# First loads over two queues with a later context transpose, and a cross attention softmax in two halves

### What does this kernel compute?

```python
kv_c = kv @ w_kv_comp
q_nope = (qc @ w_q_up).reshape(b, lq, H, HD)
q_rope = _rope((qc @ w_q_rope).reshape(b, lq, H, R), jnp.arange(lq)[None, :, None])
scores = (jnp.einsum('bqhd,bkhd->bhqk', q_nope, k_nope) + jnp.einsum('bqhr,bkr->bhqk', q_rope, k_rope)) * scale
good = (k_idx <= q_seg) & (k_idx >= q_seg - LOOKBACK)      # three keys to a query
attn = jax.nn.softmax(jnp.where(good[:, None, :, :], scores, neg), axis=-1)
out = jnp.einsum('bhqk,bkhd->bqhd', attn, v).reshape(b, lq, H * HD)
return out @ w_out
```

### What was edited?

At the start, ScalarE's queue loads the identity and the first 512 columns of the small tile, and the first attention's weights move up to second place on SyncE's queue. TensorE waits for the two small loads alone. The transposes of the context and their copies move into the first attention, behind its third pair of heads. In layer 1's cross attention the softmax is done for tiles 0 to 3, then their values, then the softmax and values of tiles 4 to 7. TensorE transposes by tile and projects each tile one step behind; ScalarE does the second half's exponentials after the copy of tile 0.

```diff
 # first attention
+        def context():
+            ...
+            pe.wait_ge(g_ready, 2)
+            for t in range(TILES):
+                nc.tensor.transpose(PS[:, 2 + t // 4, (t % 4) * 128:(t % 4 + 1) * 128], c.CTX[:, t, :], c.ident).then_inc(ctx_psum, 1)
...
             values(p)
+            if p == 2:
+                context()
...
 # layer 1's cross attention, TensorE
+        def transposed(t):
+            pe.wait_ge(ov_ready, t + 1)
+            pe.wait_ge(part_ready, t + 1)
+            if t >= 4:
+                pe.wait_ge(ot_ready, t - 3)
             for i in range(4):
...
+                out, chunk = PS[:, t % 4, 128 * i:128 * i + 128], slice(128 * i, 128 * i + 128)
+                nc.tensor.matmul(out, OV[:, t, chunk], c.ident, start=True, stop=False)
+                last = nc.tensor.matmul(out, VP[:, t, chunk], c.ident, start=False, stop=True)
+            last.then_inc(ot_psum, 1)
...
+        for t in range(TILES):
+            transposed(t)
+            if t >= 1:
+                projected(t - 1)
+        projected(TILES - 1)
 # ScalarE
+        exponentials(0)
+        for t in range(TILES):
+            if t == 1:
+                exponentials(1)
+            if t == 4:
+                act.wait_ge(out_psum, 1)
+            act.wait_ge(ot_psum, t + 1)
+            nc.scalar.copy(OTc[:, :, 128 * (t % 4):128 * (t % 4) + 128], PS[:, t % 4, :].rearrange("p (i t) -> p i t", i=4)).then_inc(ot_ready, 1)
 # VectorE
+        dve.wait_ge(summed, WINDOW * TILES)
+        for half in range(HALVES):
+            softmax(half)
+            for t in range(4 * half, 4 * half + 4):
+                values(t)
...
 # setup
         sp.dma_start(c.X, ins["x"].rearrange("(t p) d -> p t d", p=128)).then_inc(c.x_loaded, 16)
-        sp.dma_start(c.const_tile, ins["consts"]).then_inc(c.consts_loaded, 16)
+        sp.dma_start(c.weights["l0_attn"], ins["w_l0_attn"]).then_inc(c.loaded["l0_attn"], 16)
+        sp.dma_start(c.const_tile[:, 128:], ins["consts"][:, 128:]).then_inc(c.consts_loaded, 16)
...
     def tensor(pe, own):
-        pe.wait_ge(c.consts_loaded, 16)
-        pe.wait_ge(c.ctx_loaded, 16)
-        pe.wait_ge(c.small_loaded, 16)
+        pe.wait_ge(c.masks_loaded, 16)
+        pe.wait_ge(c.ident_loaded, 16)
         pe.wait_ge(c.sem("fills"), 2)
-        for t in range(TILES):
-            nc.tensor.transpose(c.PS[:, 2 + t // 4, (t % 4) * 128:(t % 4 + 1) * 128], c.CTX[:, t, :], c.ident).then_inc(ctx_psum, 1)
-        pe.wait_ge(ctx_ready, 2)
 
     def scalar(act, own):
...
+        act.dma_start(c.ident, ins["consts"][:, 0:128]).then_inc(c.ident_loaded, 16)
+        act.dma_start(c.small_tile[:, 0:512], ins["small"].bitcast(BF16)[:, 0:512]).then_inc(c.masks_loaded, 16)
```

More of the change, by code:

```diff
@@ L273, in l0_attn @@
     out_psum = c.sem("l0_attn_out_psum")
+    ctx_psum, ctx_ready = c.sem("ctx_psum"), c.sem("ctx_ready")
     PAIRS = 16
@@ L329, in transposed_back @@
             if b == 0:
-                pe.wait_ge(g_ready, 2)
+                pe.wait_ge(ctx_ready, 2)
             if b >= 2:
@@ L337, in transposed_back @@
             last.then_inc(y_back, 1)
+        def context():
+            pe.wait_ge(c.consts_loaded, 16)
+            pe.wait_ge(c.ctx_loaded, 16)
+            pe.wait_ge(c.small_loaded, 16)
+            pe.wait_ge(g_ready, 2)
+            for t in range(TILES):
+                nc.tensor.transpose(PS[:, 2 + t // 4, (t % 4) * 128:(t % 4 + 1) * 128], c.CTX[:, t, :], c.ident).then_inc(ctx_psum, 1)
         scores(0)
@@ L435, in scalar @@
             nc.scalar.activation(G[:, 512 * half:512 * half + 512], PS[:, 2 + half, :], ACT.Silu).then_inc(g_ready, 1)
+        for half in range(HALVES):
+            act.wait_ge(ctx_psum, 4 * half + 4)
+            nc.scalar.copy(c.CTXT[:, 512 * half:512 * half + 512], PS[:, 2 + half, :]).then_inc(ctx_ready, 1)
         for b in range(B):
@@ L1777, in tensor, with projected @@
             queries(t)
-        for half in range(HALVES):
-            for i in range(4):
[L1780 to L1797, removed]
+        def transposed(t):
[3 more added lines that the diff above has]
+                pe.wait_ge(ot_ready, t - 3)
+            for i in range(4):
+                out, chunk = PS[:, t % 4, 128 * i:128 * i + 128], slice(128 * i, 128 * i + 128)
+                nc.tensor.matmul(out, OV[:, t, chunk], c.ident, start=True, stop=False)
+                last = nc.tensor.matmul(out, VP[:, t, chunk], c.ident, start=False, stop=True)
+            last.then_inc(ot_psum, 1)
+        def projected(t):
+            pe.wait_ge(ot_ready, t + 1)
+            for i in range(4):
+                last = nc.tensor.matmul(PS[:, 6 + t // 4, 128 * (t % 4):128 * (t % 4) + 128], OTc[:, i, 128 * (t % 4):128 * (t % 4) + 128],
+                                        W2[:, i, :], start=i == 0, stop=i == 3)
+            if t % 4 == 3:
+                last.then_inc(out_psum, 1)
+        for t in range(TILES):
[3 more added lines that the diff above has]
+        projected(TILES - 1)
     def scalar(act, own):
@@ L1820, in scalar, with exponentials @@
             nc.scalar.copy(Q[:, t % 2, :, 64:96], PS[:, 3 * (t % 2) + 2, :].rearrange("p (h e) -> p h e", h=16)).then_inc(q_ready, 1)
[L1821 to L1828, removed]
+        def exponentials(half):
+            act.wait_ge(exp_ready, half + 1)
+            sc = SC[:, 4 * half:4 * half + 4]
+            nc.scalar.activation(sc, sc, ACT.Exp, scale=SCALE).then_inc(exp_done, 1)
+        exponentials(0)
[6 more added lines that the diff above has]
+            nc.scalar.copy(OTc[:, :, 128 * (t % 4):128 * (t % 4) + 128], PS[:, t % 4, :].rearrange("p (i t) -> p i t", i=4)).then_inc(ot_ready, 1)
     def vector(dve, own):
@@ L1905, in vector, with softmax, values @@
             sums(t)
[L1907 to L1925, removed]
-        for t in range(TILES):
+        def softmax(half):
+            tiles = slice(4 * half, 4 * half + 4)
+            sc, m, d = SC[:, tiles], mx[:, tiles], den[:, tiles]
+            dve.wait_ge(summed, WINDOW * 4 * (half + 1))
+            own.settle()
+            own(nc.vector.tensor_tensor(sc, sc, bcast(VM[:, tiles], 3, 16), ALU.add))
+            own.settle()
+            own(nc.vector.tensor_tensor(m, sc[:, :, 0, :], sc[:, :, 1, :], ALU.max))
+            own.settle()
+            own(nc.vector.tensor_tensor(m, m, sc[:, :, 2, :], ALU.max))
+            own.settle()
+            nc.vector.tensor_tensor(sc, sc, bcast(m, 2, WINDOW), ALU.subtract).then_inc(exp_ready, 1)
+            dve.wait_ge(exp_done, half + 1)
+            own(nc.vector.tensor_tensor(d, sc[:, :, 0, :], sc[:, :, 1, :], ALU.add))
+            own.settle()
+            own(nc.vector.tensor_tensor(d, d, sc[:, :, 2, :], ALU.add))
+            own.settle()
+            own(nc.vector.reciprocal(d, d))
+            own.settle()
+            nc.vector.tensor_tensor(sc[:, :, 2, :], sc[:, :, 2, :], d, ALU.mult).then_inc(probs_ready, 1)
+            own(nc.vector.tensor_tensor(probs[:, tiles], sc[:, :, 0:2, :], bcast(d, 2, 2), ALU.mult))
+            own.settle()
+        def values(t):
             ov = OV[:, t, :].rearrange("p (h e) -> p h e", e=KD)
@@ L1947, in gpsimd @@
                 nc.gpsimd.tensor_tensor(PR[:, j - 1, :, :], Q[:, t % 2, :, :], bcast(KG[:, t, j, :], 1, 16), ALU.mult).then_inc(prod, 1)
-        pool.wait_ge(probs_ready, 1)
         for t in range(TILES):
+            if t % 4 == 0:
+                pool.wait_ge(probs_ready, t // 4 + 1)
             nc.gpsimd.tensor_tensor(VP[:, t, :].rearrange("p (h e) -> p h e", e=KD), bcast(SC[:, t, 2, :], 2, KD),
@@ L2673, in setup @@
     nc = c.nc
-    ctx_psum, ctx_ready = c.sem("ctx_psum"), c.sem("ctx_ready")
     def sync(sp, own):
         sp.dma_start(c.X, ins["x"].rearrange("(t p) d -> p t d", p=128)).then_inc(c.x_loaded, 16)
-        sp.dma_start(c.const_tile, ins["consts"]).then_inc(c.consts_loaded, 16)
+        sp.dma_start(c.weights["l0_attn"], ins["w_l0_attn"]).then_inc(c.loaded["l0_attn"], 16)
+        sp.dma_start(c.const_tile[:, 128:], ins["consts"][:, 128:]).then_inc(c.consts_loaded, 16)
         sp.dma_start(c.CTX, ins["ctx"].rearrange("(t p) d -> p t d", p=128)).then_inc(c.ctx_loaded, 16)
-        sp.dma_start(c.small_tile, ins["small"].bitcast(BF16)).then_inc(c.small_loaded, 16)
+        sp.dma_start(c.small_tile[:, 512:], ins["small"].bitcast(BF16)[:, 512:]).then_inc(c.small_loaded, 16)
         for block in c.stages:
-            if any(block in later for later in c.reload_at.values()):
+            if block == "l0_attn" or any(block in later for later in c.reload_at.values()):
                 continue
@@ L2697, in tensor @@
     def tensor(pe, own):
-        pe.wait_ge(c.consts_loaded, 16)
-        pe.wait_ge(c.ctx_loaded, 16)
-        pe.wait_ge(c.small_loaded, 16)
+        pe.wait_ge(c.masks_loaded, 16)
+        pe.wait_ge(c.ident_loaded, 16)
         pe.wait_ge(c.sem("fills"), 2)
-        for t in range(TILES):
```

(10 more changed lines are left out.)

### What did one profiled run look like?

How to read it: one execution, slowest core, us unless ns; L and a number is a source line. 1 busy time by engine, 2 the same in 40 slices (tenths; PEclk the granted TensorE clock), 3 DMA queues, 4 the chain that set the end, 5 groups by cost and what they waited for, 6 DMA issues and landing times. The chain is left out here.

```text
span 1093.7 us, 15967 instructions
## 1 busy us (share of the span) xinstructions
PE 815.3 (75%) x5969; PEld 591.4 (54%) x5969; DVE 611.6 (56%) x1414; ACT 349.3 (32%) x683; POOL 316.2 (29%) x318
## 2 busy tenths in 40 slices
PE   4974797892686275688877755999999996167994
PEld 2542453581353164567645433677777686144994
DVE  2654872323669962886666787764345545843222
ACT  1110474331121111245535541444342332011331
POOL 1354200203238723332221211000053433415232
PEclk9985798896688676999989886999999998558897
DMA  9302200361000003544473000000000000005685
GB/s 370 148 2 86 70 7 1 93 189 36 20 1 1 0 1 73 111 92 85 112 203 88 3 1 1 2 1 2 1 2 1 2 1 1 0 1 184 211 285 161
DMA packets 44678, 72.44 MB, mean 66 GB/s; under 512 B 4817, under 2 KB 36737, under 8 KB 43033
## 3 DMA queue, kind: packets, MB, share of 16 engines
q1 hardware_dynamic: 38921, 65.72, 20.4%
q0 software_dynamic: 1728, 3.59, 1.0%
q10 hardware_dynamic: 3952, 2.10, 0.7%
HBM read 58.65 MB, written 15.89 MB: 68 GB/s over the span
## 5 line engine op out<-in xcount | busy, mean ns | idle before, releaser
L847 DVE TENSOR_REDUCE space<-PS 128x2 f32<-128x512 f32 x128 | 83.2, 686 | 40.1 <-PE PS L651 39.7
L2544 DVE TENSOR_REDUCE space<-PS 128x2 f32<-128x512 f32 x64 | 43.3, 689 | 83.0 <-PE PS L2242 82.8
L831 ACT ACTIVATE annex<-PS 128x384 f32<-128x384 f32 (+1 forms) x128 | 67.2, 544 | 57.9 <-PE PS L662 29.2
L2279 PEld LDWEIGHTS PS<-space 128*128 128x128 f32 x512 | 61.2, 191 | 16.8 <-issue 16.5
L2279 PE MATMUL PS<-space 128*128 128x65 f32 x512 | 68.6, 280 | 0.0
L2259 PE MATMUL PS<-space 64*128 64x256 f32 x256 | 67.1, 403 | 0.2 <-ACT space L2362 0.2
L1947 POOL TENSOR_TENSOR space<-space 128x1536 f32<-128x1536 f32 x16 | 54.6, 3435 | 32.7 <-ACT space L1820 26.4
L2242 PE MATMUL PS<-space 64*128 64x256 f32 x256 | 62.7, 401 | 0.1
L1170 PE MATMUL PS<-space 128*128 128x128 f32 x444 | 58.2, 287 | 4.2 <-ACT space L1239 2.3
L1305 DVE TENSOR_TENSOR space<-PS,space 128x512 f32<-128x512 f32 (+1 forms) x28 | 19.2, 687 | 74.3 <-ACT space L1232 69.2
L1170 PEld LDWEIGHTS PS<-space 128*128 128x128 f32 x444 | 54.4, 200 | 6.8 <-issue 3.8
(11 more groups left out here) (492 smaller groups left out, 2196.3 us busy)
## 6 DMA issues: line engine op xcount, KB each, us to landing
space<-in_e_l_ffn SPq DMA_DIRECT2D x22, 768.0 KB, 4.6
space<-in_e_l_ffn SPq DMA_DIRECT2D x23, 192.0 KB, 3.0
l_ffn_sorted<-in_slots SPq DMA_DIRECT2D x2, 1584.0 KB, 25.6
space<-l_attn_scratch_k SPq DMA_DIRECT2D x8, 384.0 KB
space<-l_ffn_sorted SPq DMA_DIRECT2D x10, 264.0 KB, 4.2
weights<-in_w_l_xattn SPq DMA_DIRECT2D x1, 2504.0 KB, 15.2
weights<-in_w_l_attn SPq DMA_DIRECT2D x1, 2124.0 KB, 12.0
space<-l_xattn_scratch_q SPq DMA_DIRECT2D x4, 512.0 KB, 3.4
```

The costliest lines, as they stand in the source:

```text
L831: nc.scalar.activation(P[:, u % 8, 0:keys], PS[:, 3 + u % 2, 0:keys], ACT.Exp).then_inc(exp_done, 1)
L847: nc.vector.tensor_reduce(m[:, :, at_h], max_bank(u).rearrange("p (c k) -> p c k", c=2), AX_X, ALU.max).then_inc(max_done, 1)
L2279: last = nc.tensor.matmul(out, p[:, 256 * kc + 128 * qc:256 * kc + 128 * qc + 128], VB[:, b % 2, kc, h, :], start=kc == 0, stop=kc == 1)
L2544: nc.vector.tensor_reduce(MX[:, b % 2, :, h], PS[:, max_bank[a], :].rearrange("p (c k) -> p c k", c=2), AX_X, ALU.max).then_inc(max_done, 1)
```

### How long did it take before?

| what | before |
|---|---|
| time, median of 3 (lowest to highest) | 1099.58 us (1098.29 to 1102.47) |
| time of the profiled execution, its span | 1095.55 us, 1093.7 us |
| mean granted clock of TensorE | 0.861 |
| busy: PE, DVE, ACT, POOL | 75%, 56%, 32%, 29% |
| first load issued; X arrives (first BATCH_NORM_STATS2) | 0.74; 5.02 us |
| constants, 1,563 KB: issued; us to landing | 1.26; 7.6 |
| small tile, 640 KB: issued; us to landing | 2.35; 9.8 |
| first attention's weights, 705 KB: issued; us to landing | 4.71; 9.2 |
| first moments of the first layernorm | 6.70 us |
| first use of the constants in the first attention (L369) | 23.76 us |
| values of one tile on DVE (L1931, L1932, L1934), start to start | 2.05 us |
| first and last value tile's last DVE operation start | 386.18, 400.56 us |
| last sum over the layer 1 cross attention's output (L247) starts | 417.07 us |

### What was predicted before the run?

The prediction took the start and layer 1's cross attention as chains of engines waiting on one another. Net gains of 5.8 and 7.3 us sum to 13.1, giving 1086.5 us, range 1082.5 to 1092.

### Faster or slower?

The edit saved 1.1% of the run time.

The kernel after took 1088.74 us, the median of 4 runs (1084.99 to 1089.32); the kernel before took 1099.45 us beside it (4 runs, 1098.29 to 1102.47). The ratio is 0.9891, with a 95% interval of 0.9866 to 0.9916. That is 12.0 us off 1099.45 by the ratio (9.2 to 14.7 by its interval), and 10.7 us by the medians. The time predicted was 1086.5 us with a range of 1082.5 to 1092.

A forecast was written before the change was run, and what follows sets the result against it.

The forecast's parts named there:

- The filler needs only two small loads and the first moments.: Start: filler runs from about 7 to 10.4 us, and the first attention's matmuls begin near 13.2, 6.8 us earlier.
- X comes 0.4 us later because it shares the transfer engines.: Start: X lands some 0.4 us later for sharing the engines, already counted in matmuls beginning near 13.2 us.
- The start's net gain: Start: matmuls 6.8 us earlier, less about 1.0 us for context transposes inside the attention; net 5.8 us.
- The context costs 1.0 us inside the attention.: First attention: the eight context transposes return where TensorE has little slack, costing about 1.0 us.
- The first tile is ready at 5.35 us behind the softmax's start, at the half clock, and continuous work brings the full one.: Layer 1's cross attention: tile 0 ready near 385.5 us, 3.4 us at half clock, then full clock from continuous work.
- the wait of 0.6 us for the copy behind the second exponentials: Layer 1's cross attention: TensorE waits about 0.6 us for that copy, counted in its ending near 409.7 us.
- 7.3 was forecast: Layer 1's cross attention: TensorE ends near 409.7 us, not 417.03, by projecting tile by tile after a halved softmax.
- The halves: Layer 1's cross attention: halved, the first softmax ends about 1.5 us sooner.
- The sum carries to the end.: Whole kernel: both places are waiting chains, so 5.8 and 7.3 us, sum 13.1, come off the end.
- The way to a slower kernel: Layer 1's cross attention: clock stays low, TensorE ends at 428 us, 11 later; 1105 us in all; slower given 0.02.

### Why was the prediction right, and where its steps were off?

The main cause of the outcome is that two chains of waits were cut, in about the sizes forecast. At the start TensorE no longer stands behind the landing of the small tile and the context's transposes and copies: its first attention begins 6.28 us earlier (13.70 us for 19.98), with 1.0 paid back in the attention. In layer 1's cross attention TensorE projects each tile right behind its transposes and works without a gap: the stage from the first softmax operation to the last sum takes 29.36 us for 36.92. With the start's part alone the kernel took 0.9952 of its time before (0.993 to 0.9975), with the cross attention's alone 0.9959 (0.9934 to 0.9983); together 0.9891 (0.9866 to 0.9916), 1088.74 us. The forecast was 1086.5, within 1082.5 to 1092.

Point by point:

- *The filler needs only two small loads and the first moments.* This held. With the new loads, but the context put back ahead of the filler, the attention's first matmul came at 21.54 us, later than before the change (19.98); with the old loads and the context moved it came at 17.40, and with both at 13.70. Neither half does the work of both: TensorE was behind the small tile's landing (12.43 us before) and then behind the context.
- *X comes 0.4 us later because it shares the transfer engines.* Mis-sized: 0.86 us (5.88 for 5.02), and 5.63 to 5.82 in the other kernels with the new loads. The load right behind X on its own queue was 1,563 KB of constants and is now 705 KB of weights; what is new is the second queue, whose 192 KB are issued at 0.74 and 1.21 us, beside X. How the 0.86 us come about was not tried further. The Trainium skill's page "DMA: Bandwidth & Descriptors", section "Issuing engines are not separate DMA queues", says that transfers started by different engines end up on the same 16 DMA engines and interleave; the trace agrees with it, as X, the first issue of its own queue, needed 5.1 us to land for 4.3 before. The start's net gain was 5.26 us, where 5.8 was forecast, and the later X is most of the difference.
- *The context costs 1.0 us inside the attention.* 1.02 measured.
- *The first tile is ready at 5.35 us behind the softmax's start, at the half clock, and continuous work brings the full one.* The first transposes came at 5.35. The clock rose 4.43 us behind them where 3.4 was forecast, but the wait of 0.6 us for the copy behind the second exponentials did not come: the copy was done at 390.43 us and TensorE was still in its third tile's transposes until 390.84. With the loads of before, where the clock rose after 2.91 us, that wait was there, 0.23 us long, and the stage took 29.09 us. So two terms missed in opposite directions, and the gain of 7.56 us where 7.3 was forecast owes part of its closeness to that.
- *What in it brings the gain.* With one softmax over all tiles and the rest of the change the stage took 30.14 us, so projecting each tile right behind its transposes brings 6.8 us of the 7.6. Before, TensorE had the half clock for 9.48 us between VectorE's tiles, and 19.3 us of work left when the clock rose. The halves let TensorE start 1.43 us sooner, as forecast (1.5), but shorten the stage by only 0.8 us against the one execution with one softmax, as the clock there rose 3.15 us behind the first transpose and not 4.43. Where the second exponentials stand matters more: put ahead of the first copy they cost 2.4 us.
- *The sum carries to the end.* Of the 13.1 us forecast, 12.0 show by the ratio and 10.7 by the medians; the ratio's interval, 9.2 to 14.7, holds 13.1, so no shortfall is shown for the whole. For the cross attention's part alone it is less sure: 4.5 us show, and the 7.3 forecast lie at the very edge of the interval (1.9 to 7.3). The start's part fits (5.3 us, 2.8 to 7.7). The prediction had no term for gains lost behind the stages, and one such place is seen: layer 0's router matmuls took 3.26 us after and 1.93 before, as the windows below show, so the gain of 4.56 us at the layernorm ahead of them (185.46 and 180.90) was 2.96 at the next layernorm (260.83 and 257.87). The same row took 2.53 to 3.27 us in the profiled executions of all five kernels that have the context in the attention, and 1.93 to 1.95 in the three that have it at the start. That these five lose here is seen, one execution of each; why it goes with that part of the change was not tried.

The windows of the kernel before from that layernorm's filler and transposes to the router's matmuls. The columns are the window, its length, the busy time of TensorE's matmuls, its weight loads, VectorE, ScalarE and GpSimd, then the granted clock, the DMA share and GB/s:

```profile
189.00:190.97 1.97, 1.97 (x6) 0.86 (x5) 1.07 (x5) 0.00 (x0) 1.22 (x4) 0.50 0.00 0
190.97:192.40 1.43, 1.43 (x8) 1.18 (x7) 1.07 (x5) 0.54 (x1) 0.00 (x0) 0.68 0.00 0
192.40:193.19 0.79, 0.03 (x1) 0.03 (x1) 0.00 (x0) 0.75 (x3) 0.00 (x0) 1.00 0.00 0
193.19:195.12 1.93, 1.93 (x17) 1.93 (x18) 0.00 (x0) 1.16 (x1) 0.00 (x0) 1.00 0.00 0
```

The same stretch of the kernel after:

```profile
184.40:186.00 1.60, 1.60 (x6) 0.59 (x5) 0.66 (x3) 0.00 (x0) 1.26 (x4) 0.64 0.00 0
186.00:187.80 1.80, 1.80 (x9) 0.97 (x7) 1.48 (x6) 0.58 (x1) 0.00 (x0) 1.00 0.00 0
187.80:188.63 0.83, 0.07 (x1) 0.03 (x1) 0.00 (x0) 0.71 (x2) 0.00 (x0) 1.00 0.00 0
188.63:190.00 1.37, 1.37 (x8) 1.37 (x9) 0.00 (x0) 1.16 (x1) 0.00 (x0) 0.63 0.00 0
190.00:191.89 1.89, 1.89 (x10) 1.89 (x11) 0.00 (x0) 0.00 (x0) 0.00 (x0) 0.50 0.00 0
```

Before, the clock rose late in the transposes and the router had it at 1.00. After, it rose already in the filler, was at 1.00 while TensorE followed VectorE's tiles and stood idle for the copies, and fell to 0.50 inside the router's matmuls. The instructions, and TensorE's idle times ahead of the filler and the router (2.61 and 0.77 us), are the same in both; the moments of rise and fall differ. The Trainium skill's page "TensorE: Matmul & The Clock Gate", Part 1, says that the gate's cadence runs free of the kernel, so that the point of the rise varies between runs. No run here isolates this, and it alone does not say why the five kernels and the three part by where the context stands; the cause stays open.

The way to a slower kernel, in which the clock stays down through the interleaved work, did not happen: that stage ran at 0.99 from 386.70 on. But a fall of the clock is what made the kernel with the old loads and the context moved slow (1101.53 us, one run): it had 0.50 from 56 to 70 us in the first attention, and lost 7.6 us between the fifth pair of heads and the attention's first output.

### What carries over to other kernels?

Where a second engine takes its input tile by tile, let it finish each tile (here transpose, copy, project one tile behind) rather than finish a step for all tiles; with 2.7 us of TensorE work to a tile behind 2.05 of VectorE work this was worth 6.8 us of a 36.9 us stage, while cutting the softmax ahead of it in two was worth 0.8 to 1.0. At a kernel's start, ask what the first matmuls truly need: here moving work that is not needed (the context) brought the first attention 2.6 us forward, and splitting off the bytes that are (192 KB) 3.7 more; the split without the move brought nothing. On an engine that works in order, an instruction that waits for a late producer belongs behind whatever others already wait for: the other way round it cost 2.4 us here.

### What did the runs show of the hardware?

One kernel's single executions spread more than either part of this change is worth: the cross attention's part alone took 1090.4 to 1100.3 us in ten runs, the kernel before 1096.76 to 1106.21 in fourteen. The granted clock of TensorE is one cause that the traces show: it fell to 0.50 in the middle of a busy attention in one kernel and not in the others, and in layer 0's router matmuls in five kernels out of eight. The code behind layer 1's cross attention, the same in all eight profiled kernels, took 676.6 to 684.7 us. So a gain of 5 us could be read in one trace's stage to 0.3 us (the changed cross attention took 29.09, 29.09, 29.09 and 29.36 us in four kernels), but in the kernel's time only from many runs.
